# Moving the second layer's first chunk ahead inside the attention loop of a two-layer Trainium2 kernel

## Chip, cores and metric

One core of a Trainium2 chip runs the whole program. The time is the device time of one execution in microseconds (us). Engine names: PE is TensorE (PEld its weight loads), DVE is VectorE, ACT is ScalarE, POOL is GpSimd, SP is SyncE. Each runs its own list of instructions in order, and they meet only at semaphores.

## The reference

The input is x of shape (2, 1024, 128), float32: 2048 tokens of 128 numbers. Two layers follow each other, and in each both branches read the same normalised rows.

```python
xn = layernorm(x)
x = x + attention16heads(xn) + moe64experts_top3_cap64(xn)      # layer 0
xn = layernorm(x)
x = x + rwkv(xn) + moe8experts_top2(xn)                         # layer 1
# rwkv: r,v,k = split(xn @ W_rvk.T); a recurrence over the tokens gives wkv;
#       (sigmoid(r) * wkv) @ W_out.T
```

Layer 0's attention has 16 heads of size 8 with unit-length queries and keys. Its mixture of experts (MoE) gives each token to three of 64 experts with 64 slots each. Layer 1's recurrence runs over tokens and is cut into chunks; a chunk starts from the state the chunk before left. Its MoE computes all eight experts for all tokens and weighs them with gates that are zero but for two.

## The kernel before

**Tiling.** The 2048 tokens are 16 tiles of 128, in four chunks (c = 0 to 3) of 512 tokens. Attention runs over 128 steps n (`TILES`), called tiles here: 16 groups g of eight key tiles, where a group is one chunk of queries with four of the 16 heads. Groups 0 to 3 give chunk 0, groups 4 to 7 chunk 1, and so on. One tile n has three parts: PE makes scores (L1293) for two halves of two heads pairs; ACT takes their exponent in two halves of 128x1024 (L545); PE multiplies them with the values (L1307). PE's code for tile n issues the scores of tile n+1 (second half) and n+2 (first half) and the values of tile n-1. The scores fill four PSUM banks, so a half can be written only when ACT has read the half of the tile before. Where n is in `PAIRED`, both score halves are issued ahead of both value halves.

At the end of each group (tile 8g) DVE copies the result out (`evacuate`, L799), PE turns it (`tokens_out`, L1318, at tile 8g+1), and DVE divides by the sums (`divide`, L806 and L808, in the same tile).

**What is threaded into the tiles.** Other work is written by hand into this loop, as `if n == ...` lines, one list for each engine. An engine meets them in the order of its own list and stops there if what it needs isn't ready. Layer 0's MoE fills tiles 32 to 83. It ends when its results are written to a table `slot_out` in DRAM. From there POOL gathers each token's three rows: `gather(c)` issues twelve indirect DMAs (L397), in four groups of three; ahead of each group but the first POOL waits until the group before has landed. Two buffers, `xn` for even and `y_rows` for odd chunks, hold them.

Then comes the start of layer 1 for chunk 0 and part of chunk 1, by these steps:

- `attention_cols` (PE L1402), `attention_rows` (DVE L967), `attention_out` (PE L1410): the attention output times its weight, into bank 5
- `combine` (DVE L918): the gathered rows are added to the residual `BASE`
- `x1_norm` (DVE L930 to L936), `x1_scale` (DVE L943 to L960, with an inverse root in twelve short operations), `normed` (PE L1416, four transposes), `normed_cols` (DVE L971): layer 1's normalised rows, and turned
- `keys_logits` (PE L1421 and L1429), `values_in` and `receptance` (PE L1421): projections k, v, r and the gate's logits; their copies on DVE or ACT
- `gates_in`, `gate_exps`, `gates`, `gates_out`, `gates_cols`: gates of the eight experts
- `time_mix`, `time_mix_first`, `state_exps`, `time_mix_states`, `output_exps`, `time_mix_out` (DVE L1043 to L1049), `time_mix_end` (DVE L1052 and L1055): the recurrence; POOL has four products of it in `mix`
- `finish` (PE L1455, L1458) and `mixed` (DVE L1071): the output product and its addition

**After the attention** comes a loop of 32 expert steps e, eight for each chunk: PE `up2` (L1551), ACT relu (L607), PE `down2` (L1560), DVE `accumulate` (L1063). The steps above for chunks 1 to 3 are threaded in there: chunk y's step number `at` is `e - MIX_FROM[y]`. `at` 0 is keys and logits, 1 values, 2 receptance, 3 the gates' transposes together with the attention output of chunk y+1, 9 is `finish`. In this loop the copies of keys and values are ACT's.

POOL's list around the change is gather 0, gather 1, mix 0, gather 2, combine 2, mix 1, gather 3, combine 3, mix 2, mix 3.

## Time and profile before

| | us |
|---|---|
| median of 3 runs | 560.49 |
| lowest and highest | 558.46, 560.93 |
| profiled execution, its own time | 555.37 |
| its span, first to last instruction | 553.6 |
| PE busy | 493.5 (89%) |
| ACT busy | 373.4 (67%) |
| DVE busy | 305.7 (55%) |
| POOL busy | 146.1 (26%) |

The profiled execution is one of its own; its 555.37 us lies 5.12 us under the median. The last exponent of the attention starts 409.01 us into the span, the first expert multiplication of layer 1 at 411.57 us; the last instruction of PE ends at 549.6 us. Names in rows are cut by the profile: `region_a`, `region_b`, `bank` and `x_rows` are `region_a`, `region_b`, the PSUM banks and `x1_rows`. A PE instruction in float32 shows up twice or more in a count (one 128x512 product is "x2").

### The profile page before, as it was taken

The page shows a single profiled execution, that of the slowest core. Times are in us where ns is not written, and L with a number is a line of the kernel's source. Part 1 is how long each engine was busy: PE and PEld are TensorE (multiplying, and loading weights), DVE is VectorE, ACT ScalarE, POOL GpSimd, SP SyncE. Part 2 cuts the span into 40 slices and gives each one's busy share as a digit, 9 for nine tenths or more (in the row PEclk, how much of TensorE's full clock was granted, in tenths as well). Part 3 has the DMA queues.
Part 4 walks back from the last instruction along what each step waited for, and adds up shares of the span by engine and source line. Part 5 has one row for each costly group of instructions (what it writes and reads, how often), then busy time and mean ns, then how long its engine had stood idle before and what let it go on. Part 6 is the DMA issues. An engine that isn't in the chain of part 4 may idle for free.

```text
span 553.6 us, 11357 instructions
## 1 busy us (share of the span) xinstructions
PE 493.5 (89%) x4601; PEld 261.9 (47%) x4602; DVE 305.7 (55%) x814; ACT 373.4 (67%) x459; POOL 146.1 (26%) x133
## 2 busy tenths in 40 slices
PE   2974999898998988988998989898899999999997
PEld 2652223342454454453554323232346767767675
DVE  6699997533242433342431113458754994994993
ACT  2736888765878778778689777879854644553631
POOL 4049200302202202202000255412562646300300
PEclk9996799999999999998999889999999999999999
DMA  5200000474378769779714611100110010000000
GB/s 141 76 2 0 2 1 2 108 245 113 84 235 272 226 225 248 235 236 231 243 59 135 186 31 35 32 7 2 30 30 1 11 53 15 1 20 1 20 0 20
DMA packets 38540, 50.01 MB, mean 90 GB/s; under 512 B 3580, under 2 KB 20248, under 8 KB 38488
## 3 DMA queue, kind: packets, MB, share of 16 engines
q1 hardware_dynamic: 35524, 43.84, 24.3%
q0 software_dynamic: 2560, 5.25, 5.8%
q8 instruction: 37, 0.61, 0.5%
q10 hardware_dynamic: 404, 0.20, 0.1%
q14 instruction: 15, 0.12, 0.1%
HBM read 45.07 MB, written 4.19 MB: 89 GB/s over the span
## 4 chain that ended last, share of the span: by engine, by line
PE 59%; DVE 7%; ACT 7%; issue 3%; another core or an unknown queue 1%; DVEq 0%
PE bank L1307 15%; PE bank L1560 8%; PE scores L1551 8%; PE scores L1293 7%; PE bank L1341 5%; PE bank L1363 5%; ACT region_b L545 5%; PE bank L1353 3%; PE bank L1421 2%; DVE region_a L1052 2%; DVE base L1063 1%; PE bank L1318 1%; DVE h_rows L893 1%; PE bank L1410 1%
## 5 line engine op out<-in xcount | busy, mean ns | idle before, releaser
L545 ACT ACTIVATE region_b<-scores 128x1024 f32<-128x1024 f32 x256 | 244.6, 1036 | 73.8 <-PE scores L1293 71.3
L1307 PE MATMUL bank<-region_b 128*16 128x256 f32 x2048 | 151.6, 396 | 0.9 <-DVE av_out L799 0.9
L1293 PE MATMUL scores<-region_b 32*128 32x512 f16 x512 | 83.7, 396 | 17.4 <-ACT region_b L545 15.9
L607 ACT ACTIVATE region_b<-scores,small_cols 128x512 f32<-128x512 f32 x64 | 43.6, 685 | 48.9 <-PE scores L1551 48.9
L388 POOL DMA_INDIRECT region_a<-xn_rows,slot_token x32 | 32.6, 1017 | 165.5 <-PE bank L1329 112.1
L1307 PEld LDWEIGHTS bank<-region_b 128*16 128x16 f32 x2048 | 42.1, 96 | 59.6 <-issue 44.8
L1560 PEld LDWEIGHTS bank<-region_a,region_b 128*128 128x128 f32 x512 | 62.0, 192 | 15.0 <-issue 15.0
L1293 PEld LDWEIGHTS scores<-region_b 32*128 32x128 f16 x512 | 20.6, 91 | 97.6 <-ACT region_b L545 65.0
L1560 PE MATMUL bank<-region_a,region_b 128*128 128x128 f32 x512 | 62.2, 275 | 0.0
L1551 PE MATMUL scores<-x_rows,region_a 128*128 128x512 f32 x128 | 60.9, 598 | 0.0
L1063 DVE SCALAR_TENSOR_TENSOR base<-bank,g,base 128x128 f32<-128x128 f32 x128 | 36.0, 343 | 26.9 <-PE bank L1560 26.5
L397 POOL DMA_INDIRECT xn<-slot_out,slot_gather x24 | 24.6, 1024 | 75.7 <-DMA slot_out<-slots_io 54.6
L1341 PE MATMUL bank<-region_a,slots_io 128*64 128x512 f32 x128 | 32.8, 609 | 13.2 <-DVE h_rows L893 13.1
L893 DVE COPY h_rows<-bank 128x512 f32<-128x512 f32 x32 | 21.5, 689 | 33.7 <-PE bank L1341 27.7
L799 DVE COPY av_out<-bank 128x512 f32<-128x512 f32 x16 | 11.1, 692 | 43.0 <-PE bank L1307 40.5
L1363 PE MATMUL bank<-region_a,xn 128*64 128x128 f32 x512 | 33.1, 285 | 0.5 <-issue 0.5
L1363 PEld LDWEIGHTS bank<-region_a,xn 128*64 128x64 f32 x512 | 29.1, 142 | 8.2 <-issue 8.2
L909 DVE TENSOR_TENSOR slots_io<-bank,region_a 128x512 f32<-128x512 f32 x8 | 5.5, 692 | 49.5 <-PE bank L1363 49.5
L397 POOL DMA_INDIRECT y_rows<-slot_out,slot_gather x24 | 25.4, 1058 | 23.3 <-DMA y_rows<-slot_out,slot_gather 15.9
L1551 PEld LDWEIGHTS scores<-x_rows,region_a 128*128 128x128 f32 x128 | 22.3, 190 | 19.0 <-issue 18.6
L901 DVE TENSOR_TENSOR xn<-bank,region_a 128x512 f32<-128x512 f32 x32 | 21.3, 688 | 16.2 <-PE bank L1353 16.2
L1341 PEld LDWEIGHTS bank<-region_a,slots_io 128*64 128x64 f32 x128 | 7.3, 135 | 30.8 <-issue 30.8
(233 smaller groups left out, 574.8 us busy)
## 6 DMA issues: line engine op xcount, KB each, us to landing
region_a<-in_L_ffn_w SPq DMA_DIRECT2D x64, 512.0 KB, 4.8
region_a<-in_L_ffn_b SPq DMA_DIRECT2D x17, 128.0 KB
slot_out<-slots_io SPq DMA_DIRECT2D x8, 256.0 KB
region_a<-in_L_attn_x SPq DMA_DIRECT2D x4, 256.0 KB, 4.6
xn_rows<-xn SPq DMA_DIRECT2D x1, 1024.0 KB, 5.1
region_a<-in_L_ffn_W SPq DMA_DIRECT2D x1, 1024.0 KB
out<-base SPq DMA_DIRECT2D x4, 256.0 KB, 2.3
region_a<-xn_rows,slot_token POOLq DMA_INDIRECT x32, 4.8
```

The costliest lines, as they stand in the source:

```text
L388: g.indirect_dma_start(ring_in[m % RING], None, xn_rows, bass.IndirectOffsetOnAxis(IDX[:, m:m + 1], 0), bounds_check=T - 1, oob_is_err=Tru ...
L397: g.indirect_dma_start(YGS[c % 2][:, t - CH * c, k, :], None, slot_out, bass.IndirectOffsetOnAxis(SLG[:, k, t:t + 1], 0), bounds_check=SLO ...
L545: a.activation(PR[:, n % PBUF, 2 * h:2 * h + 2, :], S[:, 2 * h:2 * h + 2, :], ACT.Exp, scale=SCALE).then_inc(s["exp_done"], 1)
L607: a.activation(HS[:, e % 2, k], ps[2 * (e % 2) + k][:], ACT.Relu, bias=COL[:, HC1 * e + k:HC1 * e + k + 1]).then_inc(s["relu_done"], 1)
L893: v.tensor_copy(HB[:, i], ps[5 + i % 2][:]).then_inc(s["h_sb"], 1)
L1063: last = v.scalar_tensor_tensor(y, ps[4 + 3 * (e % 2)][:, D * t:D * t + D], G8[:, c, t, e:e + 1], y, ALU.mult, ALU.add)
L1293: last = mm(S[:, j], KT[head, hg, keys], QT[head, hg, BLK * c:BLK * c + BLK], start=True, stop=True)
L1307: last = mm(AV[32 * j:32 * j + VW, cols], VA[:, tile, HG * (g % NHG) + j, :], PR[:, st % PBUF, j, cols], start=(st == 0 and half == 0), st ...
L1341: last = mm(ps[5 + i % 2][CAP * e:CAP * e + CAP, :], BT[:, P * i + CAP * e:P * i + CAP * e + CAP], ring_w1[i][:, e, :], start=True, stop=True)
L1363: last = mm(ps[7][CAP * e:CAP * e + CAP, D * i:D * i + D], HTS[:, i, P * c + CAP * e:P * c + CAP * e + CAP], ring_w2[i][:, e, c, :], start ...
L1551: mm(ps[2 * (e % 2) + k][:], MW1[:, e, P * k:P * k + P], XN2T[:, c, :], start=True, stop=True).then_inc(s["up2"], 1)
L1560: last = mm(ps[4 + 3 * (e % 2)][:, D * t:D * t + D], HS[:, e % 2, k, P * t:P * t + P], MW2[:, e, k, :], start=(k == 0), stop=(k == HC1 - 1))
```

## The change

Three things are changed. `gather(c)` no longer waits between its groups of three. Layer 1's steps for chunk 0 stand at earlier tiles: DVE's `combine(0)` at 95 in place of 98, `x1_norm(0)` at 96 in place of 100, PE's `normed(0)` at 99 in place of 106, `finish(0)` at 120 in place of 125, and so on. Chunk 1 moves with them, and its steps `at` 0 to 2 now stand at tiles 122 to 127, with the copies of keys and values on DVE; `MIX_FROM` begins three expert steps earlier for each chunk, so chunk 1 enters the expert loop at `at` 3. Nine tiles are now in `MIXED` (paired) where six were.

```diff
-    MIX_FROM = {1: 0, 2: 10, 3: 20}
+    MIX_FROM = {1: -3, 2: 7, 3: 17}
-    MIXED = (94, 109, 111, 112, 118, 125)
+    MIXED = (88, 101, 103, 104, 110, 120, 122, 124, 125)
 # POOL, gather(c)
-                    if t > CH * c:
-                        pool.wait_ge(gathered[c], 16 * TOPK * (t - CH * c))
 # ACT
-                if n == 113: gate_exps(0)      # 114 receptance, 115 state_exps, 118 output_exps
+                if n == 104: gate_exps(0)      # 106 receptance, 107 state_exps, 110 output_exps
+                if n == 125: gate_exps(1)
+                if n == 127: receptance(1)
```

The same for the lists of DVE and PE, as the tile at which each step stands (a dash: in the expert loop):

| step | before, c=0 / c=1 | after, c=0 / c=1 |
|---|---|---|
| PE attention_cols, attention_out | 92, 94 / 116, 118 | 86, 88 / 108, 110 |
| DVE attention_rows | 93 / 117 | 87 / 109 |
| DVE combine | 98 / 106 | 95 / 108 |
| DVE x1_norm, x1_scale | 100, 102 / 120, 121 | 96, 97 / 114, 115 |
| PE normed | 106 / 123 | 99 / 117 |
| DVE normed_cols | 107 / 124 | 100 / 118 |
| PE keys_logits, values_in, receptance | 109, 111, 112 / - | 101, 103, 104 / 122, 124, 125 |
| DVE gates_in, keys, time_mix | 110 / - | 102 / 123 |
| DVE values_in | 112 / - | 104 / 125 |
| DVE gates | 113 / - | 105 / 126 |
| PE gates_out | 115 / - | 107 / - |
| DVE time_mix_first, gates_cols | 114, 116 / - | 106, 108 / - |
| DVE time_mix_states, time_mix_out, time_mix_end | 116, 119, 122 / - | 110, 113, 117 / - |
| PE finish, DVE mixed | 125, 126 / - | 120, 121 / - |

On DVE, this is the place before `normed(1)`, first as it stood, from chunk 0's `time_mix_out` to the start of chunk 1's scaling. `av_out` is evacuate, `norm2` and `heads_out` are divide.

```order
L1043 TENSOR_TENSOR region_a<-region_a,h_rows 128x512
L1044 TENSOR_TENSOR region_a<-region_a,h_rows 128x512
L1045 TENSOR_TENSOR region_a<-region_a 128x512
L1047 TENSOR_TENSOR region_a<-region_a 128x512
L1049 SCALAR_TENSOR_TENSOR region_a<-region_a 128x512
L799 COPY av_out<-bank4 128x512
L930 TENSOR_TENSOR base<-base,bank5 128x512
L933 BN_STATS bn<-base 128x6 x4
L936 BN_AGGR mean_var<-bn 128x2 x4
L806 RECIPROCAL norm2<-bank7 128x16
L808 TENSOR_TENSOR heads_out<-bank7,norm2 128x32 x4
L943 TENSOR_SCALAR var_n<-mean_var 128x4
```

The same place after, where line numbers are two higher:

```order
L801 COPY av_out<-bank4 128x512
L808 RECIPROCAL norm2<-bank7 128x16
L810 TENSOR_TENSOR heads_out<-bank7,norm2 128x32 x4
L1045 TENSOR_TENSOR region_a<-region_a,h_rows 128x512
L1046 TENSOR_TENSOR region_a<-region_a,h_rows 128x512
L1047 TENSOR_TENSOR region_a<-region_a 128x512
L1049 TENSOR_TENSOR region_a<-region_a 128x512
L1051 SCALAR_TENSOR_TENSOR region_a<-region_a 128x512
L932 TENSOR_TENSOR base<-base,bank5 128x512
L935 BN_STATS bn<-base 128x6 x4
L938 BN_AGGR mean_var<-bn 128x2 x4
L945 TENSOR_SCALAR var_n<-mean_var 128x4
```

`time_mix_out(0)` and `x1_norm(1)` stood ahead of the divide and now stand behind it, in front of the scaling of chunk 1.

On PE, the last tiles of the attention and the first expert step, before (`mb2` is `finish`, `wg` the logits, `w_cols` with 128x512 a projection, bank 7 from `av_out` tokens_out):

```order
L1455 MATMUL bank6<-w_cols,region_a 128x128 x4
L1458 MATMUL bank6<-mb2,xn 128x128 x4
L1293 MATMUL scores<-region_b 128x512 x2
L1307 MATMUL bank4<-region_b 16x256 x24
L1551 MATMUL scores<-x1_rows,region_a 128x512 x2
L1318 MATMUL bank7<-ident,av_out 128x128 x4
L1551 MATMUL scores<-x1_rows,region_a 128x512 x2
L1560 MATMUL bank4<-region_a,region_b 128x128 x8
L1421 MATMUL bank6<-x1_rows,w_cols 128x512
L1429 MATMUL bank5<-wg,x1_rows 128x8 x4
```

And after, from chunk 1's values (tile 124) to the first expert step's end:

```order
L1431 MATMUL bank5<-x1_rows,w_cols 128x512
L1303 MATMUL scores<-region_b 128x512 x4
L1317 MATMUL bank4<-region_b 16x256 x8
L1431 MATMUL bank6<-x1_rows,w_cols 128x512
L1303 MATMUL scores<-region_b 128x512 x2
L1317 MATMUL bank4<-region_b 16x256 x24
L1567 MATMUL scores<-x1_rows,region_a 128x512 x2
L1328 MATMUL bank7<-ident,av_out 128x128 x4
L1567 MATMUL scores<-x1_rows,region_a 128x512 x2
L1576 MATMUL bank4<-region_a,region_b 128x128 x8
L1454 MATMUL bank5<-ident,g8 8x128 x4
L1412 MATMUL bank6<-ident,heads_out 128x128 x4
```

`finish(0)` has gone up to tile 120, the three projections of chunk 1 have come in from the expert loop, and the first expert step is followed by chunk 1's gates and chunk 2's attention output.

## Rows read from the trace of the kernel before

**Rows 1.** The page: busy time of the engines; granted clock in 40 slices of 13.8 us.
```profile
PE 493.5 (89%) x4601; PEld 261.9 (47%) x4602; DVE 305.7 (55%) x814; ACT 373.4 (67%) x459; POOL 146.1 (26%) x133
...
PEclk9996799999999999998999889999999999999999
```

**Rows 2.** Stretches of the run: busy time of each engine, TensorE's granted clock, DMA share.
```profile
core 0: us, PE busy (x) PEld busy (x) DVE busy (x) ACT busy (x) POOL busy (x), PEclk, DMA share, GB/s
330.00:340.00 10.00, 9.47 (x89) 4.08 (x90) 0.69 (x1) 7.45 (x9) 5.64 (x6) 0.83 0.15 32
...
415.00:440.00 25.00, 25.00 (x148) 18.33 (x147) 17.11 (x51) 13.02 (x22) 11.01 (x10) 1.00 0.01 2
440.00:460.00 20.00, 18.76 (x107) 13.51 (x106) 16.96 (x43) 8.09 (x12) 10.74 (x11) 1.00 0.18 47
```

**Rows 3.** The chain that ended last, 355 to 560 us: start, duration, what.
```profile
366.21 1.06 PE bank L1421 x2
367.26 0.79 PE bank L1429 x8
...
383.27 0.32 PE scores L1293 x2
383.59 0.56 PE bank L1307 x8
...
417.50 0.86 PE bank L1421 x2
418.36 0.79 PE bank L1429 x8
```

**Rows 4.** Timeline of ScalarE, 360 to 379 us: start, duration, idle before in brackets.
```profile
360.09 6.52 ACT L545 ACTIVATE region_b<-scores 128x1024 f32<-128x1024 f32 x7 [1.03 <-PE scores L1293]
...
376.97 1.95 ACT L545 ACTIVATE region_b<-scores 128x1024 f32<-128x1024 f32 x2
```

**Rows 5.** Waits of TensorE, 355 to 560 us: total, times, longest.
```profile
PE scores L1293 <- ACT region_b L545: 5.6, 8, 1.3
PE bank L1455 <- DVE region_a L1055: 2.1, 2, 1.1
PE bank L1416 <- DVE x_rows L960: 0.9, 2, 0.7
PE bank L1455 <- DVE x_rows L971: 0.3, 1, 0.3
```

**Rows 6.** Timeline of VectorE, 387 to 402 us.
```profile
387.29 1.76 DVE L1043 TENSOR_TENSOR region_a<-region_a,h_rows 128x512 f32<-128x512 f32 x1
...
391.02 0.68 DVE L1049 SCALAR_TENSOR_TENSOR region_a<-region_a 128x512 f32<-128x512 f32 x1
...
394.82 0.68 DVE L930 TENSOR_TENSOR base<-base,bank 128x512 f32<-128x512 f32 x1
...
396.44 0.38 DVE L936 BATCH_NORM_AGGREGATE mean_var<-bn 128x2 f32<-128x6 f32 x4
397.78 0.26 DVE L806 RECIPROCAL norm<-bank 128x16 f32<-128x16 f32 x1 [0.95 <-PE bank L1318]
...
400.85 1.14 DVE L960 TENSOR_SCALAR x_rows<-base,mean_var,rstd 128x128 f32<-128x128 f32 x4
```

**Rows 7.** Timeline of TensorE at 402 us.
```profile
402.04 0.66 PE L1416 MATMUL bank<-ident,x_rows 128*128 128x128 f32 x4 [0.75 <-DVE x_rows L960]
```

**Rows 8.** Timeline of GpSimd: first and last gather of chunks 0 and 1.
```profile
310.89 1.01 POOL L397 DMA_INDIRECT xn<-slot_out,slot_gather  x1 [54.61 <-DMA slot_out<-slots_io]
...
359.13 1.01 POOL L397 DMA_INDIRECT y_rows<-slot_out,slot_gather  x1 [0.30 <-issue]
```

**Rows 9.** Timeline of VectorE: first operation that reads chunk 1's gathers.
```profile
361.80 3.49 DVE L918 SCALAR_TENSOR_TENSOR base<-y_rows,gates,base 128x128 f32<-128x128 f32 x12 [3.31 <-DMA y_rows<-slot_out,slot_gather]
```

**Rows 10.** Timeline of TensorE: projection of the attention output, chunks 0 and 1.
```profile
331.84 2.08 PE L1410 MATMUL bank<-w_cols,k_split 128*128 128x128 f32 x8
...
389.43 1.16 PE L1410 MATMUL bank<-w_cols,k_split 128*128 128x128 f32 x8
```

More of the change, by code:

```diff
@@ L1123, in _ @@
                         moe_in(G + 1)
-                if n == 93:
+                if n == 87:
                     attention_rows(0)
-                if n == 98:
+                if n == 95:
                     combine(0)
+                if n == 96:
+                    x1_norm(0)
+                if n == 97:
+                    x1_scale(0)
                 if n == 100:
-                    x1_norm(0)
+                    normed_cols(0)
                 if n == 102:
-                    x1_scale(0)
-                if n == 106:
-                    combine(1)
-                if n == 107:
-                    normed_cols(0)
-                if n == 110:
                     gates_in(0)
@@ L1139, in _ @@
                     time_mix(0)
-                if n == 112:
+                if n == 104:
                     values_in(0)
+                if n == 105:
+                    gates(0)
+                if n == 106:
+                    time_mix_first(0)
+                if n == 108:
+                    gates_cols(0)
+                    combine(1)
+                if n == 109:
+                    attention_rows(1)
+                if n == 110:
+                    time_mix_states(0)
                 if n == 113:
-                    gates(0)
+                    time_mix_out(0)
                 if n == 114:
-                    time_mix_first(0)
-                if n == 116:
-                    gates_cols(0)
-                    time_mix_states(0)
+                    x1_norm(1)
+                if n == 115:
+                    x1_scale(1)
                 if n == 117:
-                    attention_rows(1)
-                if n == 119:
-                    time_mix_out(0)
-                if n == 120:
-                    x1_norm(1)
-                if n == 121:
-                    x1_scale(1)
-                if n == 122:
-                    time_mix_end(0)
-                if n == 124:
-                    normed_cols(1)
+                    time_mix_end(0)
+                if n == 118:
+                    normed_cols(1)
+                if n == 121:
+                    mixed(0)
+                if n == 123:
+                    gates_in(1)
+                    keys(1)
+                    time_mix(1)
+                if n == 125:
+                    values_in(1)
                 if n == 126:
-                    mixed(0)
+                    gates(1)
             evacuate(NG - 1)
```

40 lines of the change are left out of this document (25 added, 15 removed).

## The prediction

> **What bounds the kernel now.** I read the page first, then stretches, then the chain and the waits from 355 us on. TensorE is busy 89% of the span, the others 67% and less [rows 1]. In the expert loop it is the bound outright: from 415 to 440 us it is busy all 25.00 us, and from 440 to 460 us 18.76 of 20 [rows 2]. In the attention two engines are level. A tile costs ScalarE two exponents, 6.52 / 7 = 0.93 us each, so 1.86 us [rows 4]. It costs TensorE two score steps of 0.32 and two value steps of 0.56, so 1.76 us [rows 3]. So TensorE has 0.1 us to spare in a tile without other work and none in a tile with it, and its waits on the exponents after 355 us are 5.6 us in 8 places [rows 5]. What matters for this change is therefore where TensorE's work for chunk 1 costs less, and which of its waits on VectorE go or come.
>
> **The gathers.** 24 gathers run from 310.89 to 360.14 us, 49.25 us; each takes 1.01 us and 0.30 us to the next [rows 8]. Without waits they need 24 x 1.31 = 31.4 us, so 17.8 us of waiting go. What waited for them was one operation: VectorE's `combine(1)`, 3.31 us, behind which only `normed_cols(0)` stood [rows 9]; TensorE's waits in that stretch show no VectorE name beyond the three of [rows 5], so the 3.31 us gave no time to the end. Packed, chunk 0's last gather is issued at 310.89 + 12 x 1.31 = 326.6 us. `combine(0)` at tile 95 comes after `attention_out(0)` of tile 94, which ran at 331.84 us [rows 10]. Chunk 1's are issued by 342.3 us and wanted at tile 108, after 360 us. I cost the gathers at nothing: they only allow the move. Bounds: 0 to +3.5 us, the whole of a `combine` [rows 9], if chunk 0's land so late that the copy-out of tile 96 stands behind it.
>
> **Work that changes place.** Chunk 1's three projections and the logits leave the expert loop: 3 x 0.86 + 0.79 = 3.4 us, all of it the bound's [rows 2, 3]. In the attention the same costs 3 x 1.06 + 0.79 = 4.0 us of TensorE [rows 3]. How much of this shows? Between the exponents at 360.09 and 376.97 us lie seven tiles [rows 4]: 16.88 us where 7 x 1.86 = 13.0 would do. The 3.9 us too much answer 4.0 us for chunk 0's projections and logits and some 0.6 us for one `tokens_out`; so 85% shows. Chunk 1's will cost 0.85 x 4.0 = 3.4 us. Sum: 0. Bounds: 2.0 us (half hidden in the waits on exponents) and 4.0 us (nothing hidden), so -1.4 to +0.6. ScalarE's new `gate_exps(1)` lies under this; `receptance(1)` comes after the last exponent. The copies that VectorE takes over from ScalarE (0.7 us each by the first row of a like copy, 0.68 at 394.82 us [rows 6]) have nothing waiting behind them before the last copy-out. Chunk 0's own steps are the same instructions at other tiles: 0. In the expert loop chunks 1 to 3 keep their distance to each other, so the two waits of TensorE for `time_mix_end`, 2.1 us, stay [rows 5].
>
> **Waits that go.** TensorE waits 0.75 us for chunk 1's scaled rows at 402.04 us [rows 7] and 0.3 us for the turned rows before `finish(0)` [rows 5]. Both stand among other TensorE work, so nothing covers them: -1.0 us. Bounds -1.3 and -0.8.
>
> **Waits that come.** They are at the two `normed`. First chunk 0, tile 99: the copy-out, `x1_norm`, the divide of tile 97, then the scaling. That is the order and the distance of two tiles that chunk 1 had before (121 to 123), so the wait is again about 0.75 us [rows 7]. No other work stands around it, and ScalarE has an exponent of 0.93 us under way when the next scores (0.32 us) are due, so some 0.5 us is covered: +0.3 us. Bounds 0 and +0.8.
>
> Then chunk 1, tile 117. Behind the divide of tile 113 VectorE now has `time_mix_out(0)`, `x1_norm(1)` and the scaling, where before it had the scaling alone. From [rows 6]: divide and scaling 401.99 - 397.78 = 4.2 us; `x1_norm` 396.82 - 394.82 = 2.0 us; `time_mix_out` 391.70 - 387.29 = 4.4 us, or 3.3 with its first product at 0.68 in place of 1.76 us. Together 9.5 to 10.6 us after the divide starts. TensorE reached `normed(1)` before, two tiles behind, at 402.04 - 0.75 = 401.29 us, 3.5 us after the divide started [rows 6, 7]. At four tiles it is there after 3.5 + 2 x 1.86 = 7.2 us, since nothing is threaded into tiles 114 to 116. So it waits 2.3 to 3.4 us; I take 2.4, since GpSimd's last product of chunk 0 will be over by then. Less the 0.5 us cover: +1.9 us. Bounds: 0 (if ScalarE's own steps slow the tiles by as much) and +3.4. Behind the waiting `normed(1)` stand the next scores, and behind them the exponents; that is why it shows. `finish(0)` at 120 comes three tiles and 0.6 us of transposes later, 6.2 us; VectorE needs 3.35 us for the reciprocal plus two operations, about 4.8 us: no wait.
>
> **Sum.** 0 - 1.0 + 0.3 + 1.9 = +1.2 us; I round to +1. The profiled execution took 555.37 us, so its like would take 556.4. The median of the three runs lies 5.12 us above it, and I forecast the median: 561.5 us.
>
> The order of two VectorE jobs against a divide thus eats what the removed waits give. A rule of the Trainium skill bears on it ("SBUF — State Buffer", section "Who interferes with whom"): a VectorE instruction with two SBUF inputs contends with a GpSimd instruction that reads SBUF. The trace agrees: `time_mix_out`'s first product took 1.76 us where a like one took 0.68 [rows 6]. By that rule chunk 2's combine on GpSimd, now inside the attention, would cost about one such delay more.
>
> **Rivals.**
> 1. *Faster: the waits don't come, and half the projections hide.* For it: the 5.6 us of waits on exponents [rows 5]; the 4 tiles between divide and `normed(1)` may be longer than 1.86 us. Against it: 85% of chunk 0's showed. Time: -3.4 + 2.0 - 1.0 = -2.4 us. A stretch of slow clock may go besides: from 330 to 340 us the granted clock was 0.83 [rows 2], that is 3.4 us at the lower of its two levels, a loss of 1.7 us, and chunk 0's `attention_out` took 2.08 us in it where chunk 1's took 1.16 [rows 10]; that one moves away. So 556.4 to 558.1, say 557.3 us.
> 2. *Slower: the wait at `normed(1)` is long and lowers the clock.* It decides from the point where VectorE is over 3 us late. Price: 3.4 in place of 2.4 us of wait, one slow stretch of 1.7 us as above, and its echo at `finish(0)`, which then has no room, 1.1 us: 1.2 + 1.0 + 1.7 + 1.1 = +5 us, 565.5 us. For it: 0.83 and the 9's of the clock line between 9 and 23 slices in [rows 1]. Against it: after 340 us TensorE waited up to 1.3 us [rows 5] with the clock full. The Trainium skill ("TensorE: Matmul & The Clock Gate", "HAM oscillation — how this bites in real kernels") has it that waits between matmul groups put the clock back, so that the next group starts cold. That speaks for this rival; the 1.3 us waits speak against it at that size.
> 3. *The packed gathers land late.* `combine(0)` holds up tile 96's copy-out: +3.5 us on the sum, 565 us. DMA share is 0.15 of the engines' time there [rows 2], so I give it little.
>
> **How the numbers follow.** Forecast 0.44, faster rival 0.28, slower rival 0.23, late gathers 0.05. A difference under 0.5% (2.8 us) can't be told from no change, since the three runs span 2.5 us. From the cases: faster 0.28, same 0.42, slower 0.30. The forecast's own range is 559 to 564 us; with the rivals it reaches from 556.5 to 565.5 us.
>
> **What would show it.** Right: TensorE waits for the scaled rows (L962 in the new numbering) 2 us or more at tile 117 and under 1 us at tile 99; 12 gathers 1.31 us apart; three projections of 1.06 us before the last exponent; the first expert multiplication 4 to 5 us later than 411.57 us, and from there to the end 3.4 us less. Wrong: the first expert multiplication less than 2 us later, or another value than 1.00 for the clock after 340 us, or `combine(0)` waiting for its gathers past tile 96.

## The result and the profile after

The changed kernel takes 595.62 us (median of 10 runs, 593.62 to 603.51), the kernel before 560.52 us beside it (10 runs, 555.50 to 564.57). The ratio is 1.0666, 95% interval 1.0621 to 1.0711: slower by 6.7%, where the forecast was 561.5 us and the range ended at 565.5 us. Some executions take a per cent or more longer at a lower granted clock; the ratios leave them out.

In every `profile` row below a time is in microseconds; in a timeline the columns are start, duration, engine, line, operation, out<-in and, in brackets, the idle time before it and what ended it. "remote" is a releaser that the trace doesn't show: the profile has no record that fits the moment at which the wait ended. The idle time is not the lateness: it also holds time in which the engine had nothing to do yet. In the changed kernel the scores stand at L1303, the values at L1317, the exponents at L543, a gather at L395, the copy-out at L801, the divide at L808 and L810, `normed` at L1426. Experiments with an added line or two shift these by as much.

The page of the changed kernel, the same parts as [rows 1]:

```profile
span 598.0 us, 11356 instructions
...
PE 517.6 (87%) x4601; PEld 268.0 (45%) x4602; DVE 312.0 (52%) x816; ACT 373.8 (63%) x457; POOL 148.3 (25%) x133
...
PEclk9995999898999999989987559976599979999999
...
PE 52%; DVE 11%; issue 8%; another core or an unknown queue 5%; ACT 4%; DVEq 0%
```

The span grew by 44.4 us (598.0 - 553.6). That is more than the 35.1 us between the medians, because the profiled execution of the kernel before lies 5.1 us under its median and that of the changed kernel (600.0 us) 4.4 us over its own; what follows splits this pair. TensorE does the same 4601 matmul records in 517.6 us instead of 493.5, 24.1 us more at work: the same matmuls take longer where the granted clock is lower. The other 20.3 us (80.4 idle in place of 60.1) it stood still. So the loss has two parts of about one size, and the clock line says where the first is: slices 21 to 24, 27 to 29 and 33, against 8s in slices 19, 23 and 24 in [rows 1].

The waits of the changed kernel, 300 to 500 us (total, times, longest):

```profile
ACT region_b L543 <- remote: 15.1, 4, 8.1
...
DVE av_out L801 <- remote: 10.3, 1, 10.3
...
PE bank L1426 <- DVE x_rows L962: 7.1, 2, 6.3
...
DVE norm L808 <- remote: 6.4, 1, 6.4
...
ACT region_b L605 <- remote: 5.5, 2, 4.7
...
DVE base L1065 <- remote: 5.2, 2, 3.3
```

In this stretch the kernel before has no "remote" wait. [rows 5] had TensorE's wait for scaled rows at 0.9 us in two places; it is 7.1 us now. Where the first "remote" waits stand is seen in the timelines of GpSimd, TensorE, VectorE and ScalarE of the changed kernel, 311 to 346 us:

```profile
311.04 1.01 POOL L395 DMA_INDIRECT xn<-slot_out,slot_gather  x1 [54.88 <-DMA slot_out<-slots_io]
312.35 1.01 POOL L395 DMA_INDIRECT xn<-slot_out,slot_gather  x1 [0.30 <-issue]
...
325.51 1.01 POOL L395 DMA_INDIRECT xn<-slot_out,slot_gather  x1 [0.30 <-issue]
329.42 1.13 POOL L395 DMA_INDIRECT y_rows<-slot_out,slot_gather  x1 [2.90 <-DMA xn<-slot_out,slot_gather]
...
344.25 1.01 POOL L395 DMA_INDIRECT y_rows<-slot_out,slot_gather  x1 [0.30 <-issue]
```
```profile
316.78 1.58 PE L1317 MATMUL bank<-region_b 128*16 128x256 f32 x16
318.29 2.08 PE L1420 MATMUL bank<-w_cols,k_split 128*128 128x128 f32 x8
320.30 0.51 PE L1303 MATMUL scores<-region_b 32*128 32x512 f16 x4
324.92 1.91 PE L1317 MATMUL bank<-region_b 128*16 128x256 f32 x16 [4.11 <-DVE av_out L801]
```
```profile
324.08 0.69 DVE L801 COPY av_out<-bank 128x512 f32<-128x512 f32 x1 [10.26 <-remote]
```
```profile
318.30 1.94 ACT L543 ACTIVATE region_b<-scores 128x1024 f32<-128x1024 f32 x2 [1.90 <-PE scores L1303]
328.37 2.85 ACT L543 ACTIVATE region_b<-scores 128x1024 f32<-128x1024 f32 x3 [8.13 <-remote]
...
345.40 1.02 ACT L543 ACTIVATE region_b<-scores 128x1024 f32<-128x1024 f32 x1 [3.23 <-remote]
```

The gathers do what the forecast said: twelve of them, 1.31 us apart. But from the sixth or seventh on the other engines start late. TensorE has ended the values that VectorE's copy-out reads at 318.4 us; the copy-out starts at 324.08, 5.7 us later. TensorE has ended the scores by 320.8 us; their exponents start at 328.37, 7.6 us later and 1.9 us behind the end of the last gather (325.51 + 1.01). The second row of twelve ends at 345.26 us, and ScalarE, free and with its scores written since 342.2 us, starts at 345.40. Once they have started, the copy-out (0.69 us) and the exponents (1.02) run at their usual pace. So nothing that the engines compute with was missing in these rows, and only the starts came late.

The expert loop has late starts too. The last row of twelve runs there from 462.42 to 478.95 us, and ScalarE stands idle in it:

```profile
475.40 0.69 ACT L605 ACTIVATE region_b<-scores,small_cols 128x512 f32<-128x512 f32 x1 [4.70 <-remote]
```

The kernel before has a small form of the same, at a place that the forecast didn't read. Layer 0's MoE fetches its tokens with eight rows of four indirect DMAs (L388), also 1.31 us apart. In two of these rows a divide starts late. TensorE, GpSimd and VectorE of the kernel before:

```profile
130.57 0.66 PE L1318 MATMUL bank<-ident,av_out 128*128 128x128 f32 x4
```
```profile
131.63 1.01 POOL L388 DMA_INDIRECT region_a<-xn_rows,slot_token  x1 [0.30 <-issue]
```
```profile
133.51 0.26 DVE L806 RECIPROCAL norm<-bank 128x16 f32<-128x16 f32 x1 [3.46 <-remote]
```

TensorE has ended what the divide reads at 131.23 us; the divide starts 2.3 us later and 0.9 us behind the end of the row. At 215.06 us it is the same, again 2.3 us. These are the only two "remote" waits in the whole trace of before. With no gather near, a divide starts 0.03 us behind what it reads (111.53 and 272.20 us); beside rows of three 0.9 and 0.8 us (341.17 and 397.78). So the lateness grows with the row.

Then the clock. Stretches of the changed kernel (columns as in [rows 2]):

```profile
304.00:324.00 20.00, 15.17 (x144) 6.36 (x135) 1.38 (x2) 10.29 (x11) 10.11 (x10) 0.84 0.53 148
324.00:357.00 33.00, 27.11 (x181) 5.60 (x181) 7.30 (x28) 17.89 (x18) 14.52 (x14) 0.50 0.14 31
...
400.00:450.00 50.00, 40.92 (x348) 14.45 (x348) 28.42 (x75) 26.94 (x29) 13.15 (x10) 0.74 0.03 8
```

Through the whole stretch of 33 us the granted clock is at its lower level, 1.2 GHz (0.50), and it doesn't rise though TensorE is at work nearly all the time between the two rows: eight value matmuls take 1.05 us, where they take 0.62 as soon as the clock is full again (358.36 us), a tile's half takes 1.52 us, and with that ScalarE waits for TensorE. The clock did not fall at the 4.11 us stop, though. It was low already at `attention_out`, ahead of it, and the kernel before has the same dip at the same instruction (2.08 us in both). The changed kernel, then the kernel before:

```profile
318.00:319.00 1.00, 1.00 (x7) 0.71 (x4) 0.00 (x0) 0.70 (x1) 0.70 (x2) 0.50 0.33 66
```
```profile
332.00:334.00 2.00, 2.00 (x10) 1.73 (x10) 0.00 (x0) 0.00 (x0) 1.63 (x2) 0.50 0.27 57
```

Before, the clock is full again from 336 us; in the changed kernel only from 358. TensorE had stood 1.64 us ahead of the dip in the changed kernel (314.8 to 316.5) and 1.37 us before. So the late starts lengthened a dip and did not begin it; which of the stops (4.11, 1.57 and 2.66 us) kept it low no run shows.

At the third row (389.44 to 405.72 us) it happens again, and a second effect joins it. VectorE and GpSimd of the changed kernel, 407 to 422 us, and TensorE behind them:

```profile
407.34 0.26 DVE L808 RECIPROCAL norm<-bank 128x16 f32<-128x16 f32 x1 [6.44 <-remote]
...
408.03 2.65 DVE L1045 TENSOR_TENSOR region_a<-region_a,h_rows 128x512 f32<-128x512 f32 x1
410.61 1.76 DVE L1046 TENSOR_TENSOR region_a<-region_a,h_rows 128x512 f32<-128x512 f32 x1
...
415.65 0.68 DVE L1051 SCALAR_TENSOR_TENSOR region_a<-region_a 128x512 f32<-128x512 f32 x1
```
```profile
407.39 2.75 POOL L404 TENSOR_TENSOR xn<-xn,gates 128x1536 f32<-128x1536 f32 x1 [1.67 <-DMA xn<-slot_out,slot_gather]
410.22 4.96 POOL L408 TENSOR_TENSOR base<-base,xn 128x512 f32<-128x512 f32 x3
```
```profile
402.88 1.12 PE L1328 MATMUL bank<-ident,av_out 128*128 128x128 f32 x4
...
421.95 1.12 PE L1426 MATMUL bank<-ident,x_rows 128*128 128x128 f32 x4 [6.34 <-DVE x_rows L962]
```

What the divide of tile 113 reads is ready at 404.00 us, and the divide starts at 407.34, 3.3 us late; behind it `time_mix_out(0)`, which the forecast took at 3.3 to 4.4 us, takes 8.3 us (408.03 to 416.33) beside chunk 2's combine on GpSimd, which now runs there; and TensorE stands 6.34 us at `normed(1)`.

### The profile page after: what moved, and what is told of

Read it like the earlier page. It is cut to its first block, busy times and chain, and to the rows that moved or that the text cites. A ratio compares the mean times of both kernels' runs of the same rounds, so it can differ in the third digit from the quotient of the medians.

```text
span 598.0 us, 11356 instructions
## 1 busy us (share of the span) xinstructions
PE 517.6 (87%) x4601; PEld 268.0 (45%) x4602; DVE 312.0 (52%) x816; ACT 373.8 (63%) x457; POOL 148.3 (25%) x133
## 4 chain that ended last, share of the span: by engine, by line
PE 52%; DVE 11%; issue 8%; another core or an unknown queue 5%; ACT 4%; DVEq 0%
PE bank L1317 12%; PE scores L1567 8%; PE bank L1576 8%; PE scores L1303 5%; PE bank L1351 5%; PE bank L1373 4%; PE bank L1363 3%; ACT region_b L543 2%; PE bank L1431 2%; DVE base L1065 1%; DVE region_a L1054 1%; DVE h_rows L895 1%; PE bank L1328 1%; PE bank L1468 1%
## 5 line engine op out<-in xcount | busy, mean ns | idle before, releaser
L543 ACT ACTIVATE region_b<-scores 128x1024 f32<-128x1024 f32 x256 | 246.4, 1034 | 110.5 <-PE scores L1303 91.2
L1317 PE MATMUL bank<-region_b 128*16 128x256 f32 x2048 | 164.5, 425 | 7.5 <-DVE av_out L801 4.3
L1303 PE MATMUL scores<-region_b 32*128 32x512 f16 x512 | 87.7, 419 | 20.3 <-ACT region_b L543 17.6
L1317 PEld LDWEIGHTS bank<-region_b 128*16 128x16 f32 x2048 | 43.6, 99 | 72.9 <-issue 56.8
L388 POOL DMA_INDIRECT region_a<-xn_rows,slot_token x32 | 32.5, 1017 | 165.5 <-PE bank L1339 112.2
L1303 PEld LDWEIGHTS scores<-region_b 32*128 32x128 f16 x512 | 20.8, 92 | 107.7 <-ACT region_b L543 65.2
L1567 PE MATMUL scores<-x_rows,region_a 128*128 128x512 f32 x128 | 64.1, 625 | 0.0
L801 DVE COPY av_out<-bank 128x512 f32<-128x512 f32 x16 | 11.1, 691 | 63.7 <-issue 30.1
L395 POOL DMA_INDIRECT xn<-slot_out,slot_gather x24 | 25.1, 1044 | 61.7 <-DMA slot_out<-slots_io 54.9
L415 POOL TENSOR_TENSOR region_a<-region_a,h_rows 128x512 f32<-128x512 f32 x4 | 4.9, 1232 | 110.9 <-DVE h_rows L1024 110.9
L395 POOL DMA_INDIRECT y_rows<-slot_out,slot_gather x24 | 25.7, 1070 | 9.7 <-issue 6.7
```

What stands on the lines that cost most here:

```text
L388: g.indirect_dma_start(ring_in[m % RING], None, xn_rows, bass.IndirectOffsetOnAxis(IDX[:, m:m + 1], 0), bounds_check=T - 1, oob_is_err=Tru ...
L395: g.indirect_dma_start(YGS[c % 2][:, t - CH * c, k, :], None, slot_out, bass.IndirectOffsetOnAxis(SLG[:, k, t:t + 1], 0), bounds_check=SLO ...
L543: a.activation(PR[:, n % PBUF, 2 * h:2 * h + 2, :], S[:, 2 * h:2 * h + 2, :], ACT.Exp, scale=SCALE).then_inc(s["exp_done"], 1)
L1303: last = mm(S[:, j], KT[head, hg, keys], QT[head, hg, BLK * c:BLK * c + BLK], start=True, stop=True)
L1317: last = mm(AV[32 * j:32 * j + VW, cols], VA[:, tile, HG * (g % NHG) + j, :], PR[:, st % PBUF, j, cols], start=(st == 0 and half == 0), st ...
L1567: mm(ps[2 * (e % 2) + k][:], MW1[:, e, P * k:P * k + P], XN2T[:, c, :], start=True, stop=True).then_inc(s["up2"], 1)
```

## The experiments

Two questions: is it the packed gathers or the new places of the steps; and what in a packed row does the harm. All ratios are against the kernel before, measured beside each.

### Gathers and moves apart

`e1_sched_with_waits`: the changed kernel with the landing waits back.

```diff
+                    if t > CH * c:
+                        pool.wait_ge(gathered[c], 16 * TOPK * (t - CH * c))
```

> The changed kernel with the three waits inside each chunk's gathers put back, so only the moved steps remain. Theory A (an unbroken row of twelve gathers makes ScalarE and VectorE react late, and TensorE's clock falls in what follows): the late starts of 3 to 8 us are gone and the time is 559 to 565 us, which tests my first sum of +1 us for the moves. Theory B (the moved steps themselves starve TensorE, and its clock falls): the time stays at 585 us or more.

Measured: 561.63 us against 557.08, ratio 1.0082 (1.0028 to 1.0137).

`e2_before_no_waits`: the kernel before without these two lines, all else as it was.

> The kernel before with only the waits inside the gathers removed. Theory A: slower by 15 to 35 us, with idle stretches on ScalarE and VectorE between the sixth gather of a chunk and its landing. Theory B: within 3 us of the kernel before, 560 us.

Measured: 595.47 us, ratio 1.0701 (1.061 to 1.0793). So taking the waits out costs 7% with the old places and 5.8% with the new ones (1.0666 / 1.0082): the loss comes with the gathers' waits and not with the moves. The trace of e2 has the same "remote" waits (ScalarE 16.8 us, VectorE's copy-out 13.6), though `combine(0)` is three tiles later there.

What the moves do by themselves is read in e1. Its timelines of VectorE and TensorE:

```profile
338.12 3.49 DVE L922 SCALAR_TENSOR_TENSOR base<-xn,gates,base 128x128 f32<-128x128 f32 x12 [17.36 <-DMA xn<-slot_out,slot_gather]
```
```profile
342.48 1.91 PE L1319 MATMUL bank<-region_b 128*16 128x256 f32 x16 [7.55 <-DVE av_out L803]
...
349.78 0.66 PE L1428 MATMUL bank<-ident,x_rows 128*128 128x128 f32 x4 [0.62 <-DVE x_rows L964]
...
396.06 0.66 PE L1428 MATMUL bank<-ident,x_rows 128*128 128x128 f32 x4 [1.97 <-DVE x_rows L964]
```

With waits the gathers of chunk 0 land at 338 us, after the new place of `combine(0)`: VectorE stands 17.36 us, the copy-out behind it is late, and TensorE stops for 7.55 us. The two waits at `normed` are 0.62 and 1.97 us, where the forecast had 0.75 and 2.4.

`v2_reordered` takes the e1 kernel and gives chunk 0's steps a tile or two more: `combine(0)` at 96, `x1_norm(0)` and `x1_scale(0)` at 97, `normed(0)` at 101, and, ahead of `normed(1)`, `time_mix_out(0)` at 111 and `x1_norm(1)` at 112.

```diff
-                if n == 95:
-                    combine(0)
                 if n == 96:
-                    x1_norm(0)
+                    combine(0)
...
-                if n == 99:
-                    normed(0)
+                if n == 101:
+                    normed(0)
...
-                if n == 113:
+                if n == 111:
                     time_mix_out(0)
```

> An attempt at a better version: the changed kernel with the waits inside the gathers put back, combine(0) at tile 96 behind the copy-out (VectorE stood 17.4 us in it at tile 95 and TensorE 7.5 us behind that), x1_norm(0) at 97, normed(0) at 101, keys_logits(0) at 102, and time_mix_out(0) and x1_norm(1) ahead of the divide of tile 113. By my reading the 7.5 us and 2 us of TensorE's wait at normed(1) go: 552 to 556 us where the kernel before is 558 to 560. If the moved steps cost by themselves what they bring: 559 to 562 us.

Measured: 555.28 us, ratio 0.9933 (0.9889 to 0.9978), 1.5% better than e1. With its waits back, the new schedule is worth 0.7% once `combine(0)` and `time_mix_out(0)` have better places; which of the two gives it was not tried one by one. The expectation had 552 to 556 us.

### Which pause cures it

The next kernels are the changed one with different things between the groups of three gathers.

`e3_lag2`: group t waits for the landing of group t - 2, on one of two semaphores.

```diff
+                    if t > CH * c + 1:
+                        pool.wait_ge(gathered[c][t % 2], 16 * TOPK)
```

> The changed kernel where a group of three gathers waits for the group before the last, so at most six gathers are open (one more semaphore per chunk carries this). If theory A is about how many gathers are open at once: 560 to 568 us. If it is about an unbroken row of issues: this wait hardly ever holds, since a gather lands some 2.5 us after its issue, and the time is 590 us or more, like the changed kernel. Theory B: 590 us or more.

Measured: 601.51 us, ratio 1.0803 (1.0696 to 1.091). The gathers stay 1.31 us apart (0.30 us from the end of one to the start of the next), since a group has landed by the time that it is asked for: the wait never holds, and nothing is gained.

`e4_spaced`: five memsets of 512 columns, each waited for, in place of the landing wait (`link` counts an instruction's end and waits for it).

```diff
+                    if t > CH * c:
+                        for _ in range(5):
+                            link(g.memset(RA[:, 11264:11776], 0.0))
```

> The changed kernel with five small memsets on GpSimd, about 2.5 us, between its groups of three gathers, and no wait for landing. If theory A is about an unbroken row of issues, a pause without a wait is enough: 559 to 566 us. If the wait for the landing itself is what keeps the other engines fed: 590 us or more. Theory B: 590 us or more.

Measured: 563.52 us, ratio 1.0128 (1.0038 to 1.0219). No wait for the landing, and the loss is gone down to what e1 has, with the same lateness of `combine(0)` (VectorE stands 16.9 us there).

`e5_rows_of_six`: one landing wait, in the middle of the twelve.

```diff
+                    if t == CH * c + 2:
+                        pool.wait_ge(gathered[c], 16 * TOPK * 2)
```

> The changed kernel with one wait in the middle of each chunk's twelve gathers, so rows of six. In the kernel with rows of twelve the first late start of ScalarE came some 9 us, six to seven gathers, into the row. If it takes a row longer than that, this run is near the version with rows of three: 560 to 567 us. If a row of six is enough to hold the engines up for shorter: 570 to 585 us.

Measured: 570.11 us, ratio 1.0243 (1.0175 to 1.031). Rows of six still hold the others up, by less: "remote" waits of ScalarE are 7.8 us in three places, of VectorE 6.0 and 4.0.

`e6_short_pause`: one such memset.

```diff
+                    if t > CH * c:
+                        link(g.memset(RA[:, 11264:11776], 0.0))
```

> The changed kernel with one small memset on GpSimd (about 0.5 us with its chain) between the groups of three, no wait for landing. If any break in the row of gathers is enough: 560 to 566 us. If something has to drain meanwhile (what is open when the pause begins lands some 2.5 us later): 580 us or more.

Measured: 555.39 us, ratio 0.9989 (0.9937 to 1.0041). A pause of 1.30 us (0.54 for the memset, 0.77 behind it) does away with the whole 6.7%. GpSimd in e6:

```profile
309.50 1.01 POOL L397 DMA_INDIRECT xn<-slot_out,slot_gather  x1 [0.30 <-issue]
310.51 0.54 POOL L395 MEMSET region_a<- 128x512 f32 x1
311.81 1.01 POOL L397 DMA_INDIRECT xn<-slot_out,slot_gather  x1 [0.77 <-POOL region_a L395]
```

`e7_plain_dmas`: twelve plain DMAs of the same shape on the same queue. It gathers the wrong rows: neighbouring ones, not those that the tokens went to.

```diff
-                        g.indirect_dma_start(YGS[c % 2][:, t - CH * c, k, :], None, slot_out, ...)
+                        g.dma_start(YGS[c % 2][:, t - CH * c, k, :], slot_out[P * t + P * k:P * t + P * k + P])
```

> The changed kernel with each of the twelve indirect DMAs turned into a plain DMA of 128 rows on the same GpSimd queue, so the rows gathered are the wrong ones. If the hold-up comes from an unbroken row of any GpSimd DMAs: 580 us or more. If it belongs to the indirect form: 556 to 564 us.

Measured: 562.96 us, ratio 1.0111 (1.003 to 1.0193), and no "remote" waits. Twelve are issued in 6.44 us. The 1.1% that stays has another place: TensorE waits 12.8 us at `normed`, 7.4 of it once. So a queue full of transfers isn't enough for the hold-up; but twelve plain ones are also over in half the time, so this doesn't show that it takes indirect ones.

`e8_tiny_no_wait`: a memset of one column between the groups, not waited for.

```diff
+                    if t > CH * c:
+                        g.memset(RA[:, 11264 + t:11265 + t], 0.0)
```

> The changed kernel with a memset of one column between the groups of three gathers and no semaphore wait anywhere in the row. If any other GpSimd instruction breaks the row: 555 to 561 us. If GpSimd's sequencer has to stand at a wait (as in the kernel before and in the version with the short pause) for the others to go on: 585 us or more.

Measured: 586.81 us, ratio 1.0581 (1.0505 to 1.0657). Another kind of instruction in the row is no break: the gap from gather to gather stays 0.31 us, and so do the waits (ScalarE 19.7 us, 8.9 the longest).

`e11_first_two_paused`: e6's pause for chunks 0 and 1 only.

> The changed kernel with short pauses in chunks 0 and 1 and unbroken rows of twelve in chunks 2 and 3. If each unbroken row costs about alike, half of the loss of 35 us is left: 572 to 580 us. If the first two, with TensorE at the lower clock for 37 us behind them, carry most of it: 562 to 570 us.

Measured: 573.56 us, ratio 1.0346 (1.0231 to 1.0462). About half of the loss comes from the rows of chunks 2 and 3. The last of them is in the expert loop, and ScalarE has a late start there too (459.41 us, 5.93 us idle), so it isn't a matter of the attention alone; what that one row costs was not measured.

By now a landing wait, five memsets and one memset had cured it, a lagging wait and a tiny memset had not. Two readings were left: GpSimd's sequencer must stand at a wait that isn't met (A), or the gap between two gathers must be long enough (B). Four runs tell them apart.

`e12_tiny_chained` and `e13_met_wait`:

```diff
 # e12
+                        link(g.memset(RA[:, 11264 + t:11265 + t], 0.0))
 # e13
+                        pool.wait_ge(s["y_out"], 16 * ROUNDS)
```

> The changed kernel with a one-column memset between the groups of three gathers, and GpSimd's sequencer standing at a wait for that memset to end. The same memset without the wait left 5.8% of the loss, a 512-column one (0.54 us) with the wait left none (0.999). Theory A (what counts is that the sequencer comes to a wait that is not yet met, however short): 0.995 to 1.01, no wait of ScalarE or VectorE with an unknown releaser over 1 us between 311 and 360 us, clock at the higher level there. Theory B (what counts is the half microsecond in which no descriptors are written): the memset of one column takes about 0.06 us, so the loss stays, 1.04 to 1.065, with such waits of 3 to 8 us.

> The changed kernel with a wait between the groups of three gathers on a semaphore that has long had its value, so GpSimd's sequencer executes a wait instruction but doesn't stand. Theory A (the sequencer must stand at a wait): the loss stays, 1.055 to 1.07, with waits of ScalarE of 3 to 8 us with an unknown releaser. Theory A' (any wait instruction in the row, met or not, lets the others go on): 0.995 to 1.01 and no such waits. Theory B (time without descriptors counts): as A, 1.055 to 1.07.

Measured: e12 564.32 us, ratio 1.0074 (1.0024 to 1.0123), with a "remote" wait of ScalarE of 2.6 us left and two of VectorE, 4.6 and 1.9 us; e13 597.83 us, ratio 1.0658 (1.0542 to 1.0775). Both ratios fell in A's range, but A had wanted no such wait over 1 us in e12. And the memset in e12 takes 0.11 us, not the 0.06 that the expectation had, and the wait behind it makes the gap 0.89 us: the two kernels differ in the length of the gap as well. GpSimd and VectorE in e12:

```profile
315.09 0.11 POOL L395 MEMSET region_a<- 128x1 f32 x1
315.97 1.01 POOL L397 DMA_INDIRECT xn<-slot_out,slot_gather  x1 [0.77 <-POOL region_a L395]
```
```profile
323.39 0.26 DVE L810 RECIPROCAL norm<-bank 128x16 f32<-128x16 f32 x1 [4.57 <-remote]
```

`e14_long_no_wait` and `e16_gap_no_wait` have six and twenty small memsets and no wait; `e15_mid_pause` has e6's pause once, in the middle.

```diff
 # e14; e16 with range(20), one column each
+                        for j in range(6):
+                            g.memset(RA[:, 11264 + 32 * t + 5 * j:11269 + 32 * t + 5 * j], 0.0)
 # e15
+                    if t == CH * c + 2:
+                        link(g.memset(RA[:, 11264:11776], 0.0))
```

> The changed kernel with six memsets of five columns each between the groups of three gathers and no wait. Each takes about 0.11 us, so the gap without descriptors is 0.66 us and what lies between them, as long as the chained one-column memset left (0.89 us from one group to the next), and GpSimd's sequencer never stands. Theory A (the sequencer must stand at a wait that isn't met): the loss stays, 1.045 to 1.065, with waits of ScalarE over 3 us with an unknown releaser. Theory B (a pause of most of a microsecond in the writing of descriptors is what helps): 0.995 to 1.015 and no such waits over 3 us.

> The changed kernel with one chained 512-column memset in the middle of each twelve, so two rows of six gathers and a pause of 1.3 us. One landing wait at that place left 2.4% of the loss. If the length of an unbroken row decides, and not how long the pause in it is: 1.015 to 1.035, with waits of ScalarE with an unknown releaser of 2 to 4 us. If any one break is enough: 0.995 to 1.01.

> The changed kernel with twenty memsets of one column each between the groups of three gathers and no wait. Six such took 0.29 us together and left a gap of 0.44 us between two gathers, so twenty should leave some 0.9 to 1.1 us, as long as or longer than the gap of 0.88 us of the chained one-column memset, which took the loss down to 0.7%. Theory A (GpSimd's sequencer must stand at a wait that isn't met): the loss stays, 1.04 to 1.065, with waits of ScalarE over 3 us with an unknown releaser between 311 and 350 us. Theory B (a gap of nearly a microsecond without descriptors is what helps): 0.995 to 1.015 and no such waits over 3 us.

Measured: e14 1.0406 (1.0283 to 1.0529); its six memsets overlapped and made a gap of 0.44 us only, so it fell short of what it was to test. e15 565.49 us, 1.0126 (1.0022 to 1.0229), between its two ranges, so it decides neither; VectorE's copy-out still has a "remote" wait of 6.3 us in it. e16 553.83 us, 0.9991 (0.9929 to 1.0052). GpSimd and ScalarE in e16:

```profile
310.47 0.71 POOL L396 MEMSET region_a<- 128x1 f32 x20
311.54 1.01 POOL L398 DMA_INDIRECT xn<-slot_out,slot_gather  x1 [0.37 <-issue]
```
```profile
315.03 3.77 ACT L546 ACTIVATE region_b<-scores 128x1024 f32<-128x1024 f32 x4 [1.82 <-PE scores L1306]
...
320.48 9.58 ACT L546 ACTIVATE region_b<-scores 128x1024 f32<-128x1024 f32 x10 [0.46 <-PE scores L1306]
```

In e16 GpSimd never stands at a wait in the row, and the loss is gone all the same: ten exponents follow each other where the changed kernel had a hole of 8.13 us. There is no "remote" wait in its trace from 300 to 600 us. Theory A falls, B holds. Is it the gap, or only that twelve gathers take longer in all? e5 and e12 answer it: their twelve take about as long (17.5 us from 308.46 to 325.96, and 17.2 from 311.44 to 328.67), and e5, with one long gap, costs 1.0243 (1.0175 to 1.031) where e12, with three short ones, costs 1.0074 (1.0024 to 1.0123). So how many gathers stand between two gaps counts too. Put in order of the gap after each third gather, all on the changed kernel's schedule:

| between the groups | gap, us | ratio |
|---|---|---|
| nothing (the change) | 0.30 | 1.0666 |
| a met wait (e13) | 0.30 | 1.0658 |
| a lagging wait (e3) | 0.30 | 1.0803 |
| one tiny memset (e8) | 0.31 | 1.0581 |
| six tiny memsets (e14) | 0.44 | 1.0406 |
| tiny memset and wait (e12) | 0.89 | 1.0074 |
| twenty tiny memsets (e16) | 1.07 | 0.9991 |
| 512-column memset and wait (e6) | 1.30 | 0.9989 |
| landing wait (e1) | 2.3 to 4.1 | 1.0082 |
| five of these (e4) | 3.64 | 1.0128 |
| one pause after six (e15) | 1.31 | 1.0126 |
| one landing wait after six (e5) | 2.35 | 1.0243 |

In the last two rows the gap stands after the sixth gather only. The price falls with the gap until about 1 us, and rises again when the gaps are so long that `combine(0)` has no rows yet.

### A version that beats both

`e9_before_short_pause` is the kernel before, with e6's pause in place of the landing wait; `v3_pause_reordered` is e6 with `time_mix_out(0)` at 111 and `x1_norm(1)` at 112.

```diff
 # e9, in the kernel before
-                        pool.wait_ge(gathered[c], 16 * TOPK * (t - CH * c))
+                        link(g.memset(RA[:, 11264:11776], 0.0))
 # v3, in e6
-                if n == 113:
+                if n == 111:
                     time_mix_out(0)
-                if n == 114:
+                if n == 112:
                     x1_norm(1)
```

> The kernel before with the short pause in place of the wait for landing, so gathers are done earlier but no step moves. Nothing but 3.3 us of VectorE waited for them in the kernel before, so the ratio is 0.997 to 1.003. If the gathers' time was on the path: 0.994 or less.

> The changed kernel with the short pause of 0.5 us between groups of three gathers, and time_mix_out(0) at tile 111 and x1_norm(1) at 112, ahead of the divide of tile 113. With the short pause alone the ratio was 0.999. If TensorE's wait at normed(1) costs what my sum said, some 1 to 2 us go: ratio 0.993 to 0.998. If the wait is covered by the exponents anyway: 0.999 again.

Measured: e9 552.18 us, ratio 0.9913 (0.9858 to 0.9968); v3 549.31 us against 556.82, ratio 0.9918 (0.9874 to 0.9962). Both are faster than before by 0.8 to 0.9%, and their ratios can't be told apart: the shorter pause gives it without any move. v3 came out just under its range. I expected nothing in e9 (0.997 to 1.003), because no wait of TensorE hung on the gathers; what came is the other branch, 0.994 or less. In its trace, from 300 to 415 us, VectorE's 3.31 us wait of [rows 9] is gone, TensorE's waits for exponents are 8.1 us in 12 places in place of 10.8 in 16, and the first expert multiplication comes at 407.98 us in place of 411.57. Which of these comes from the other I didn't test.

```profile
PE scores L1293 <- ACT region_b L545: 8.1, 12, 1.3
```

## Why the prediction was wrong

**The step that failed.** "I cost the gathers at nothing: they only allow the move." The price worked out for them was that of their landing late (0 to 3.5 us, rival 3). They cost 5.8% by e1 and 7.0% by e2, 33 to 38 us, because a long unbroken row of gathers makes ScalarE and VectorE start late, and TensorE behind them. In before GpSimd stood at a wait between two groups of three, so none of these rows was longer than three. I had read the landing waits as idle time of an engine that isn't the bottleneck, 17.8 us free for the taking. They were also what kept the gathers from holding up the others. In the stretch that I read the longest lateness of a divide was 0.9 us; the two at 133.51 and 215.06 us, 2.3 us late beside rows of four, would have been a hint.

**The moved work: not contradicted, and its good fit is partly luck.** e6 has the moves with harmless gathers and stands at 0.9989 (0.9937 to 1.0041), where my sum of +1.2 us is 1.002. Its trace has the first expert multiplication at 415.50 us, 3.9 us later than before (I said 4 to 5), and from there to the end 138.5 us in place of 142.0, 3.5 us less (I said 3.4). But e6 also has shorter gaps than the kernel before. The kernel with those gaps and no moves is e9, at 0.9913 with its first expert multiplication at 407.98 us. Against it the moves cost 0.8% (0.9989 / 0.9913; the two intervals leave about 0 to 1.5%), and the multiplication comes 7.5 us later. With unbroken rows the moves cost nothing that can be seen (1.0666 against 1.0701 in e2). So the gain in the expert loop was sized right, and the price in the attention was too low if e9 is the measure. A part of it is clock, which the sum had at nothing. The attention's last 115 us in e6, then in e9 (columns as in [rows 2]):

```profile
300.00:415.00 115.00, 105.95 (x1020) 36.58 (x1024) 55.87 (x180) 86.78 (x96) 55.79 (x54) 0.88 0.16 42
```
```profile
300.00:415.00 115.00, 103.37 (x1047) 38.97 (x1047) 50.84 (x161) 89.38 (x100) 53.99 (x53) 0.97 0.16 43
```

**The waits at `normed`: right in place and size in e1, not in the changed kernel.** 0.62 us (forecast 0.75) and 1.97 us (2.4) in e1's rows above; in e6 TensorE doesn't wait at the first and stands 0.99 us at the second (the forecast's sign was 2 us or more). In the changed kernel the second is 6.34 us. Two things are in it that the sum had not: the divide starts 3.3 us late, and `time_mix_out(0)` takes 8.3 us. For the second I took 3.3 us "since GpSimd's last product of chunk 0 will be over by then", and named chunk 2's combine on GpSimd only in the sentence on the Trainium skill. The 3.3 us hold where the divide isn't late. In e6, which has every step at the same tile, the same five take 3.34 us (380.04 to 383.38) and the combine starts at 390.26, behind them. In e1, too, they take 3.34 us (387.04 to 390.38):

```profile
387.04 0.68 DVE L1047 TENSOR_TENSOR region_a<-region_a,h_rows 128x512 f32<-128x512 f32 x1
...
389.70 0.68 DVE L1053 SCALAR_TENSOR_TENSOR region_a<-region_a 128x512 f32<-128x512 f32 x1
```

So products that take 0.68 us alone take 1.64 to 2.65 beside GpSimd's. By the rule that I cited from the Trainium skill ("SBUF — State Buffer", section "Who interferes with whom") this is to be expected once the two meet, and the rows agree with it. It is five microseconds here and not the one delay that I gave it, and it was the packed row that made them meet.

**Rival 2** (a long wait lowers the clock, 565.5 us) had a lower clock in it and neither its place nor its size. It counted one slow stretch of 1.7 us; the changed kernel is at the lower level for all of 324 to 357 us, ahead of tile 117, and TensorE's busy time grew by 24.1 of the 44.4 us. Against it I had held waits of up to 1.3 us with the clock full [rows 5]. They were no evidence for stops of up to 4.11 us. Rival 1 had the dip at `attention_out` move away; it moved along with `attention_out` (2.08 us again).

**Rival 3** (the gathers land late) doesn't happen in the changed kernel, where GpSimd's waits for the landing end 1.7 to 2.9 us after the last is issued. Its DMA share of 0.15 was read at 330 to 340 us; where chunk 0's gathers now stand it is higher (0.53 from 304 to 324 us), and they land in time all the same. Late landing is what e1 and e4 show, when the schedule keeps its waits: 7.55 us of TensorE in e1.

**What stays open.** By what a row of indirect gathers delays the starts of others is not shown. A rule of the Trainium skill bears on it ("SBUF — State Buffer", section "Who interferes with whom"): a DMA never contends with a compute engine, and a DMA that a VectorE instruction seems to stall is one for which GpSimd was kept from making descriptors. As far as durations go the rows agree: in the row of gathers the copy-out takes 0.69 us and an exponent 1.02, as outside. That ScalarE and VectorE start up to 7.6 us late is something else, and that section says nothing of it. There are two hints: what was late were starts behind a semaphore; and on the instruction queue q8 a load that came 14 us after the one before it in the kernel before (304 and 318 us) came 21 us after it in the changed kernel (305 and 326), at the end of the row. The later load can as well follow from TensorE's standing still in between. No run took away the one or the other. Nor was it tried whether fewer bytes per gather, or gathers from another queue, would do the same. Why e9's shorter gaps gain 0.9% is open too.

## What to carry to other kernels

A wait between DMA issues of an engine can do something that no wait row names: before it is removed, look how long a row of issues the trace has ever shown, and treat a longer one as unmeasured, not as free. Look also at what other engines did beside the longest row there is: late starts, growing with the row, stood in the trace of before. To price a move, compare kernels that differ in the move alone. Here a gap of 1 us after every third gather kept the benefit and cost nothing that could be measured. When two kernels differ by a wait, compare the gap that it leaves too: a rival that predicted the same twice fell only when the gap was made without the wait.

## What the runs showed of the hardware

Beside twelve indirect DMAs issued 1.31 us apart (0.30 us between them), ScalarE and VectorE start up to 7.6 us late from about the sixth on (changed kernel: exponents 7.6 and 3.2 us, copy-out 5.7, divide 3.3), and TensorE stands behind them; a divide started 0.8 to 0.9 us late beside rows of three, 2.3 beside rows of four, and 0.03 us behind its input with no gather near. A gap of 0.89 us after every third brings the cost from 6.7% to 0.7%, one of 1.07 us to nothing that can be measured (0.9991, 0.9929 to 1.0052). In the changed kernel the granted clock stayed at 1.2 GHz from 324 to 357 us with TensorE busy 27.1 of the 33 us, and a tile that goes at 1.86 us at full clock took 3.05 us. VectorE products of 0.68 us took 1.64 to 2.65 beside GpSimd's. Twenty memsets of one column take 0.71 us together on GpSimd, and a single one with a wait for its end keeps the next gather away for 0.89 us, 0.77 of it behind the memset's end.
